# Pipelining the third attention over four elements, and giving normalisation and output biases to GpSimd

### Which function is being tuned?

```python
x = x + _L0_xattn_ref(ctx_1024, _layernorm(x), ...)              # stage a0, 16 heads of 64
x = x + _L0_ffn_ref(_layernorm(x), ...)                          # f0
x = x + _L1_xattn_ref(_layernorm(x), ctx_1024, ctx_1024, ...)    # a1, 16 heads of 8
x = x + _L1_ffn_ref(_layernorm(x), ...)                          # f1, 8 routed experts + 1 shared
x = x + _L2_xattn_ref(ctx_1024, _layernorm(x), L2_xattn_Wq)      # a2, one head of 128
x = x + _L2_ffn_ref(_layernorm(x), ...)                          # f2
x = x + _L3_xattn_ref(_layernorm(x), ctx_1024, ctx_1024, ...)    # a3, 16 heads of 8
x = x + _L3_ffn_ref(_layernorm(x), ...)                          # f3

def _L2_xattn_ref(enc_outputs, x, Wq):       # the third attention
    q = jnp.einsum('bld,hd->blh', x, Wq)
    k = jnp.einsum('bld,hd->blh', enc_outputs, Wq)
    v = k
    scores = jnp.einsum('bqh,bkh->bqk', q, k) / jnp.sqrt(jnp.float32(d_k))
    scores = jnp.where(causal, scores, -jnp.inf)      # causal: only the first 256 keys count
    attn = jax.nn.softmax(scores, axis=-1)
    return jnp.einsum('bqk,bkh->bqh', attn, v)

def _L1_xattn_ref(...):                      # a1; a3 is alike, with more biases
    ...
    return out @ Wo.T + bo
```

### What does the change do?

The elements of a2 become one pipeline (`attention2`). Their keys and values are projected by `keys_values`: elements 0 and 1 at the end of a1, element 2 at the end of f1, element 3 within a2, and ScalarE alone copies them and the queries out of PSUM. The tokens of elements 0 to 2 are turned within f1, where VectorE also takes their statistics and normalises them. In a0, a1 and a3 GpSimd normalises the tokens of elements 1 to 3, and in a1 and a3 it adds the output bias to `X`; both were VectorE's. The diff, cut to its core:

```diff
+        before_a3 = keysT[:].rearrange("p c k -> p (c k)")
+        kv2 = before_a3[:, 0:2048].rearrange("p (w r s) -> p w r s", w=2, r=ELEMENTS)
+        turned2 = before_a3[:, 2048:3072].rearrange("p (n s) -> p n s", n=2)
+        q2 = before_a3[:, 3072:3584].rearrange("p (n s) -> p n s", n=2)
...
+        def pool_normed(t, r):
+
+            return t in ("a0", "a1", "a3") and r > 0
...
-            return xnT1[:, r] if t == "f1" else xnT[:, r % 2]
+            return xnT1[:, r] if t in ("f1", "a2") else xnT[:, r % 2]
...
+            def normed(tiles, n_rstd):
+
+                pool.wait_ge(s["rstd"], n_rstd)
+                for k, x in tiles:
+                    nc.gpsimd.tensor_scalar(nrm[:, k, :], x, mv[:, k, 0:1], rstd[:, k:k + 1], ALU.subtract, ALU.mult) \
+                        .then_inc(s["normed"], 1)
+
             def ready_next(t, r):
 
-                n = before(t, r, "stats")
+                n, n_rstd = before(t, r, "stats"), before(t, r, "rstd")
+                own = [(CT + k, X[:, r, k, :]) for k in range(NT)]
                 if t == "a0":
                     pool.wait_ge(s["stats"], n + CT + NT)
                     root(mv[:], var_eps[:], rstd[:], s["rstd"])
                     n += CT + NT
+                    n_rstd += 1
+                    if pool_normed(t, r):
+                        normed([(k, ctx_tok[:, r % 2, k, :]) for k in range(CT)] + own, n_rstd)
+                        own = [(k, nrm[:, k, :]) for k in range(CT, CT + NT)]
                 pool.wait_ge(s["stats"], n + NT)
                 root(mv[:, CT:CT + NT, :], var_eps[:, CT:CT + NT], rstd[:, CT:CT + NT], s["rstd"])
+                if pool_normed(t, r):
+                    normed(own, n_rstd + 1)
...
+                if t in ("a1", "a3"):
+
+                    pool.wait_ge(s["normed"], before(t, r, "normed") + NT)
+                    for k in range(NT):
+                        if t == "a3" and (r, k) == (0, 0):
+                            pool.wait_ge(s["bo3"], 1)
+                        nc.gpsimd.tensor_tensor(X[:, r, k, :], X[:, r, k, :], (bo3_all if t == "a3" else bo[t])[:], ALU.add) \
+                            .then_inc(s[t + "_x_biased"], 1)
...
                         up1(1)
+                        pe.wait_ge(s["x_done"], before("a1", ELEMENTS - 1, "x_done"))
+                        keys_values(0, 7)
+                if t == "a1":
+
+                    pe.wait_ge(s["a1_pt_act"], ELEMENTS * PAIRS - 1)
+                    keys_values(1, 3)
                 av_both(nch * ELEMENTS - 1, range(CT))
...
+                    if r >= 1 and g == 3:
+
+                        pe.wait_ge(s["f1_logit"], ELEMENTS)
+                        pe.wait_ge(s["xnT"], before("a2", r - 1, "xnT"))
+                        turn_x("a2", r - 1)
+                pe.wait_ge(s["xnT"], before("a2", 3, "xnT"))
+                keys_values(2, 7)
+
+            def keys_values(r, bank):
+
+                mm(ps[:, bank, 0:S], wq2[:], ctxT[r][:, 0:S], start=True, stop=True)
+                for k in range(NT):
+                    m = mm(ps[:, bank, S + P * k:S + P * k + P], ctxT[r][:, P * k:P * k + P], wq2[:], start=True, stop=True)
+                m.then_inc(s["a2_kv"], 1)
+
+            def attention2(after):
+
+                t = "a2"
+
+                def queries(r):
+                    pe.wait_ge(s["xnT"], before(t, r, "xnT") + 1)
+                    mm(ps[:, 5, 0:S], wq2[:], tokensT(t, r), start=True, stop=True).then_inc(s[t + "_qproj"], 1)
+
+                def scores(r):
+                    pe.wait_ge(s[t + "_qm"], r + 1)
+                    pe.wait_ge(s[t + "_kv_sb"], r + 1)
+                    if r >= 2:
+                        pe.wait_ge(s[t + "_biased"], NT * (r - 1))
+                    for qt in range(NT):
+                        mm(ps[:, 2 * (r % 2) + qt, 0:S], q2[:, r % 2, P * qt:P * qt + P], kv2[:, 0, r, :], start=True, stop=True) \
+                            .then_inc(s[t + "_scores"], 1)
+
+                def turn(r):
+                    if r:
+                        pe.wait_ge(s[t + "_pt_dve"], NT * r)
+                    for qt in range(NT):
+                        pe.wait_ge(s[t + "_exped"], NT * r + qt + 1)
+                        for k in range(qt + 1):
+                            n = P * (qt + k)
+                            m = tr(ps[:, 4, n:n + P], prob[:, 2 * (r % 2) + qt, P * k:P * k + P], ident[:])
+                    m.then_inc(s[t + "_turned"], 1)
+
+                def values(r):
+                    pe.wait_ge(s[t + "_pt_dve"], NT * (r + 1))
+                    pe.wait_ge(s["x_done"], before(t, r, "x_done"))
+                    for qt in range(NT):
+                        for k in range(qt + 1):
+                            n = P * (qt + k)
+                            m = mm(ps[:, 6, P * qt:P * qt + P], turned2[:, r % 2, n:n + P], kv2[:, 1, r, P * k:P * k + P],
+                                   start=(k == 0), stop=(k == qt))
+                    m.then_inc(s[t + "_y"], 1)
+
+                pe.wait_ge(s["f1_y_used"], NT * 9 * ELEMENTS)
+                queries(0)
+                for i in range(ELEMENTS + 2):
+                    if i < ELEMENTS:
+                        scores(i)
+                    if i + 1 < ELEMENTS:
+                        queries(i + 1)
+                    if i == 0:
+
+                        pe.wait_ge(s[t + "_kv_sb"], 3)
+                        turn_x(t, ELEMENTS - 1)
+                    if i == 1:
+                        pe.wait_ge(s["xnT"], before(t, ELEMENTS - 1, "xnT") + 1)
+                        keys_values(ELEMENTS - 1, 7)
+                    if i >= 2:
+                        values(i - 2)
+                    if 1 <= i <= ELEMENTS:
+                        turn(i - 1)
+                    if i == 3:
+
+                        pe.wait_ge(s[t + "_kv_sb"], ELEMENTS)
                         turn_x(*after)
-
-            def attention2(r, after):
...
+                    if i == 4:
+                        route(*after)
+                        pe.wait_ge(s[t + "_biased"], NT * ELEMENTS)
+                        begin(*after)
...
+                    if u >= 5 and u % GROUPS1 == 4:
+                        ready_tokens("a2", u // GROUPS1 - 1)
+                keys_values(2, 7)
+
+            def attention2(after):
+                t = "a2"
+
+                def queries(r):
+                    act.wait_ge(s[t + "_qproj"], r + 1)
+                    if r >= 2:
+                        act.wait_ge(s[t + "_scores"], NT * (r - 1))
+                    nc.scalar.copy(q2[:, r % 2, :], ps[:, 5, 0:S]).then_inc(s[t + "_qm"], 1)
+
+                queries(0)
+                for i in range(ELEMENTS):
+                    if i + 1 < ELEMENTS:
+                        queries(i + 1)
+                    for qt in range(NT):
+                        act.wait_ge(s[t + "_biased"], NT * i + qt + 1)
+                        p, u = prob[:, 2 * (i % 2) + qt, 0:S], NT * i + qt
+                        f(p, p, ACT.Exp, bias=negmax[:, u:u + 1], scale=-1.0, accum_out=lsum[:, i, qt:qt + 1]) \
+                            .then_inc(s[t + "_exped"], 1)
+                    if i == 0:
+                        ready_tokens(t, ELEMENTS - 1)
+                    if i == 1:
+                        keys_values(ELEMENTS - 1, 7)
+                ready_tokens(*after)
+                ready_router(*after)
...
-                normed(token_tiles(t, r), n + 1)
+                if not pool_normed(t, r):
+                    normed(token_tiles(t, r), n + 1)
...
-                def add_output_bias(r):
-
-                    for k in range(NT):
-                        if t == "a3" and k == 0:
-
-                            dve.wait_ge(s["bo3"], 1)
-                        ins = v.tensor_tensor(X[:, r, k, :], X[:, r, k, :], (bo3_all if t == "a3" else bo[t])[:], ALU.add)
-                    link(ins)
-
                 def add_output(r, bank):
 
                     dve.wait_ge(s[t + "_y"], NT * (r + 1))
                     for k in range(NT):
+                        dve.wait_ge(s[t + "_x_biased"], NT * r + k + 1)
...
-            def attention2(r, after):
...
+            def attention2(after):
                 t = "a2"
...
+
+                def add_bias(r):
+                    for qt in range(NT):
+                        u = NT * r + qt
+                        dve.wait_ge(s[t + "_scores"], u + 1)
+                        if r >= 2:
+                            dve.wait_ge(s[t + "_turned"], r - 1)
+                        v.tensor_tensor_reduce(out=prob[:, 2 * (r % 2) + qt, 0:S], in0=ps[:, 2 * (r % 2) + qt, 0:S],
+                                               in1=bias2[:, qt, :], scale=-float(D ** -0.5), scalar=NEVER, op0=ALU.add, op1=ALU.min,
+                                               accum_out=negmax[:, u:u + 1]).then_inc(s[t + "_biased"], 1)
+
+                def copy_turned(r):
+                    dve.wait_ge(s[t + "_turned"], r + 1)
```

(93 more changed lines are left out.)

### What did one profiled run look like?

The page is one execution under the profiler, slowest core; times in us unless marked ns, Lnnn a source line. Parts: engine busy times, 40 slices in busy tenths (PEclk is TensorE's granted clock), DMA queues, the critical chain, the costliest instruction groups (busy, mean ns, idle before and its releaser), DMA issues. The chain is left out here.

```text
span 1127.9 us, 26606 instructions
## 1 busy us (share of the span) xinstructions
PE 997.5 (88%) x10022; PEld 773.7 (69%) x10022; DVE 747.5 (66%) x2353; ACT 662.5 (59%) x1340; POOL 71.7 (6%) x109
## 2 busy tenths in 40 slices
PE   4989998999999999998888888779999678878998
PEld 2567566657766778997555556669999455556998
DVE  3587368648745875666999996753343799995332
ACT  1467266546735763344899884244545689885443
POOL 2000000000000001000000013111110000000000
PEclk9999999999999999999899998999999699999999
DMA  5240000000000000001511100000001321110000
GB/s 154 55 141 2 1 2 1 2 1 2 2 1 1 3 2 29 1 1 50 176 50 47 47 13 1 1 1 2 1 2 41 118 58 42 48 39 2 6 6 10
DMA packets 38140, 32.73 MB, mean 29 GB/s; under 512 B 11175, under 2 KB 29822, under 8 KB 37886
## 3 DMA queue, kind: packets, MB, share of 16 engines
q1 hardware_dynamic: 38014, 31.03, 10.1%
HBM read 17.89 MB, written 0.52 MB: 16 GB/s over the span
## 5 line engine op out<-in xcount | busy, mean ns | idle before, releaser
L1157 ACT ACTIVATE prob<-prob,negmax 128x512 f32<-128x512 f32 x256 | 171.6, 722 | 19.5 <-DVE negmax L1525 19.2
L1446 DVE CUSTOM_DVE_ANT_0 prob<-ps,bias 128x768 f32<-128x768 f32 x128 | 121.2, 951 | 43.4 <-PE ps L647 43.3
L994 PEld LDWEIGHTS ps<-big,vals 128*128 128x128 f32 x1184 | 145.1, 192 | 6.3 <-DVE vals L1808 2.2
L994 PE MATMUL ps<-big,vals 128*128 128x128 f32 x1184 | 146.4, 275 | 1.5 <-DVE vals L1808 1.4
L1315 ACT ACTIVATE vals<-ps,bup_f 128x256 f32<-128x256 f32 x224 | 97.0, 474 | 65.9 <-PE ps L956 65.5
L1525 DVE CUSTOM_DVE_ANT_0 prob<-ps,bias 128x512 f32<-128x512 f32 x192 | 124.7, 687 | 11.7 <-PE ps L732 8.6
L1106 ACT ACTIVATE prob<-prob,negmax 128x768 f32<-128x768 f32 x128 | 120.0, 937 | 15.1 <-DVE negmax L1446 9.2
L732 PE MATMUL ps<-kst,qst_m 64*128 64x512 f32 x256 | 68.3, 518 | 50.8 <-DVE negmax L1525 42.8
L956 PE MATMUL ps<-xnT,big 128*128 128x256 f32 x448 | 106.1, 382 | 0.0
L647 PE MATMUL ps<-keysT,qm 64*128 64x512 f32 (+1 forms) x512 | 98.9, 503 | 8.2 <-DVE qm L1431 2.9
L684 PE MATMUL ps<-probT,vals 128*64 128x128 f32 x1536 | 98.0, 277 | 2.8 <-DVE probT L1454 2.8
(11 more groups left out here) (209 smaller groups left out, 1401.6 us busy)
## 6 DMA issues: line engine op xcount, KB each, us to landing
kst<-k_parts SPq DMA_DIRECT2D x128, 64.0 KB, 2.1
qst_m<-q_parts SPq DMA_DIRECT2D x256, 16.0 KB, 1.8
big<-in_L_ffn_We_dram SPq DMA_DIRECT2D x2, 1024.0 KB, 7.0
big<-in_L_ffn_W_dram SPq DMA_DIRECT2D x2, 1024.0 KB, 7.7
ctx_tok<-in_ctx_dram SPq DMA_DIRECT2D x4, 256.0 KB, 3.0
wkv<-in_L_xattn_Wkv_dram SPq DMA_DIRECT2D x1, 1024.0 KB, 5.6
big<-in_L_ffn_We_dram SPq DMA_DIRECT2D x8, 128.0 KB, 6.1
big<-in_L_ffn_rw_dram SPq DMA_DIRECT2D x1, 1024.0 KB, 6.0
```

Source lines behind the costliest of these rows:

```text
L994: m = mm(ps[:, 4 + n % 2, P * k:P * k + P], hT[:, u % 8 // 2, u % 2, P * k:P * k + P], w_dn[t][:, e, c, :], start=(c == 0), stop=(c == nch ...
L1157: f(p, p, ACT.Exp, bias=negmax[:, u % 32:u % 32 + 1], scale=-1.0).then_inc(s[t + "_exped"], 1)
L1446: v.tensor_tensor_reduce(out=prob[:, u % 4, 0:nk], in0=sc, in1=bias0[:], scale=-scale, scalar=NEVER, op0=ALU.add, op1=ALU.min, accum_out=n ...
```

### How long did it take before?

| what | value |
|---|---|
| median of 3 runs | 1127.88 us (1125.45 to 1133.66) |
| the profiled execution: its time, its span | 1129.68 us, 1127.9 us |
| TensorE busy | 997.5 us (88%) |
| VectorE busy | 747.5 us (66%) |
| ScalarE busy | 662.5 us (59%) |
| GpSimd busy | 71.7 us (6%) |
| granted TensorE clock, mean | 0.979 |
| one a2 element, start to start | 7.21 us |

### What happened to the run time?

The kernel now needs 1.5% less time.

The kernel after took 1113.36 us (median of 4 runs, 1112.89 to 1113.63), the kernel before 1127.01 us over 4 runs (1125.45 to 1133.66): a ratio of 0.9853, 95% interval 0.981 to 0.9897, 13.7 us less. The profiled execution of after took 1113.42 us, that of before 1129.68 us, so the two traces differ by 16.3 us of span.

A forecast was written before the change was run, and what follows sets the result against it. The prediction took VectorE to bound a1 and a3, and no engine but a chain of short steps to limit a2. Its terms, 12 + 5.5 - 3 - 1 - 4, gave about 10 us gained: 1118 us, range 1109 to 1127.

The forecast's parts named there:

- 12 us for a2: In a2, overlapping the elements in a pipeline was to cut 28.4 us to 16 us, a gain of 12 us.
- VectorE has slack: nothing: In a0, GpSimd taking over normalising was to gain nothing, as VectorE was held to have slack there.
- the term of 5.5 us: In a1 and a3, bounded by VectorE, moving 7.8 us of normalising and output biases to GpSimd was to gain 5.5 us.
- The 3 us of projections and 1 us of turning: Projections moved into a1's end and f1 were to cost 3 us, turning tokens in f1 about 1 us.
- The wait on GpSimd in f1: In f1, two GpSimd powers of 2.9 us each ahead of the root VectorE needs were to lose about 4 us.
- the sum of about 10 us: Over the whole kernel, the predicted gains less the predicted losses were to save about 10 us.

### Why was the prediction right in its sum, and where its steps missed?

The main cause of the measured 13.7 us is the third attention (a2), which went from 28.6 to 15.8 us; with only the pipeline added to the kernel before, and GpSimd's part left out, it went to 15.2 us. Against it stand 4 to 5 us that f1 lost, and beside it 5 us that a0 gained. The prediction gave 12 us for a2, from 28.4 to 16. It read rightly that no engine was the limit there. Its reason, that the elements overlap, is about half of it. With one element at a time, all other work moved ahead and TensorE kept at the full clock by unused matmuls, a2 took 21.8 us: about 6.8 us come from taking projections, copies and the wait for the last output out of each element's chain, and about 6.0 us from the overlap.

**a0: "VectorE has slack: nothing" failed, and this is the step that missed most.** With only GpSimd's normalising and output biases added to the kernel before, a0 ended at 424.8 us in place of 429.9; with only the pipeline added it ended at 428.9. The step took a share of the stage for slack. In before's page VectorE idles 43.4 us ahead of a0's mask-and-maximum instruction, waiting for TensorE; but each engine works its own list in order, and six tiles to be normalised stood right ahead of scores that were ready. From one pair to the next 5.68 us passed where they stood, and 4.01 without them. The Trainium skill, "PSUM — Partial Sum Buffer", section "Engine vs sequencer instructions", calls the queues of ScalarE, VectorE and GpSimd strict FIFO. The trace agrees, both here and in f1, where GpSimd's root for a2 had its statistics at 691.7 us and started at 698.9, behind two powers.

**a1 and a3: the term of 5.5 us was too large.** With GpSimd normalising in a0 alone, a3 and f3 took 247.0 us in place of 245.3, and all runs agree with it, 245.1 to 245.9 us where GpSimd had this work and 246.8 to 247.1 where VectorE had it: some 1.7 us come from there. In a1 no gain is shown: f0 and a1 took 252.9 to 254.9 us with GpSimd and 253.3 to 254.8 with VectorE. VectorE had 132.28 of 140 us of work in a1 before, and the step counted 5.5 of the 7.8 us freed in both stages as gained. From the first mask-and-maximum instruction of a1 to its last, 143.6 us passed before and 143.7 after, at a mean clock of 0.94 in both, so the clock does not explain it either. Part of the freed time came back as a wait: the idle time ahead of this instruction that ends with a score matmul grew from 9.4 to 13.2 us in the two stages. What holds a1 in VectorE's place is not settled.

**The 3 us of projections and 1 us of turning, charged to a1's end and f1, were not lost.** With GpSimd's root put ahead of its powers, f1 took 37.4 us with all of that work in it; before it took 39.3 us, and 37.7 us at the full clock, without it. TensorE's gaps in f1 took it in: it was busy 32.83 us of the 37.4 with that work and 31.67 of the 37.7 without. f0 and a1, with a1's end, were not clearly longer either: 252.9 to 254.9 us in six kernels with the moved projections, 254.1 and 254.3 in two without.

**The wait on GpSimd in f1 was foreseen, 4 us; it costs 5.6.** The mechanism was as told: two powers of 2.9 us stood ahead of the root that VectorE waited for, 6.87 us, and TensorE stood 4.66 us. With the order of these two items changed, and nothing else, f1 fell from 43.0 to 37.4 us and the kernel to 1107.1 us. What the 4 us left out is for the most part the clock: after that gap TensorE ran 4.6 us at half speed (two up matmuls took 1.06 us there and 0.60 us at the full clock behind it), which by these figures is an estimated 2.3 us, and in the reordered kernel f1 had clock 1.00. The Trainium skill, "TensorE: Matmul & The Clock Gate", section "What's actually happening", has it that "the default state is throttled, and activity releases the throttle". The traces agree, with 0.50 behind the gap and 1.00 without it.

So the measured 13.7 us lie near the sum of about 10 us in part by luck, with terms missed both ways: 5 us too little in a0 and 4 charged for moved work that cost nothing that shows, against 3 to 4 too much in a1 and a3 and 1.6 too little for the wait in f1. Read by stage, the traces differ by 5.2 + 1.0 - 3.7 + 12.8 - 0.5 + 1.5 = 16.3 us; their executions lie 2.7 us above and 0.1 us above the medians.

### What carries over to other kernels?

A stage in which no engine is full, run element after element, can hide two gains: work that can leave each element's chain and elements that can overlap. A run with one of the two tells them apart, and it has to look at the clock as well. Before the result of a helper engine is wanted earlier, read its list in order: one item that waits for late data holds up everything behind it, and moving the early item ahead was worth 5.6 us in f1 here without any work saved. Idle time of an engine over a stage is no slack for an item that stands in its list ahead of an operand that others wait for.

### What did the runs show of the hardware that was not expected?

GpSimd's times against VectorE's for the same tiles, in the groups by line of the kernel after:

```profile
L522 POOL TENSOR_SCALAR nrm<-ctx_tok,mv,rstd 128x128 f32<-128x128 f32 x12 | 9.4, 795 | 0.3
...
L574 POOL TENSOR_TENSOR X<-X,bo_a 128x128 f32<-128x128 f32 x8 | 3.5, 456 | 0.0
```

GpSimd took 0.80 us to normalise a tile, 2.3 times VectorE's 0.34 us in the kernel before, and 0.46 us to add a bias, 1.6 times VectorE's 0.28 there. The operation with one tensor in was the slower one on GpSimd, and the one with two the faster. The Trainium skill, "GPSIMD Engine Reference", section "Engine selection", puts it the other way, two-input operations about 2 times slower and one-input ones "roughly line-rate". The measurement differs, and for these two instructions it decides.

With a2's elements one at a time, filling TensorE's gaps with unused matmuls brought a2 from clock 0.79 and 24.2 us to 1.00 and 21.8 us: more work, less time in that stage. The whole kernel was not faster by it, 1119.72 us and 1118.49 without them.
